# Values and sums of an attention head in one product of 64 weight columns

### What is the reference?

```python
qh = q.reshape(b * h, d // h, m)       # b 8, h 8 heads, 32 channels a head, m 512
kh = k.reshape(b * h, d // h, -1)
vh = v.reshape(b * h, c // h, -1)
qk = jnp.einsum('bdm,bdn->bmn', qh, kh) * scale
sm = jax.nn.softmax(qk, axis=-1)
ret = jnp.einsum('bmn,bcn->bcm', sm, vh)
```

### What was edited?

vt, the tile of value weights, gets 64 columns a head: 32 of values and 32 of ones. GpSimd sets the ones once. One product a head and key chunk then gives values and sums, 64 partitions of a bank; two heads share a bank, so that a visit has two banks of pairs, each copied whole by ScalarE. The values are loaded by four DMAs a visit, with the four heads' columns apart by 64. The sums are stored from the copied pairs by two DMAs. The values of a head now stand on other partitions than its output rows, and GpSimd multiplies in four operations of 32 partitions. The last visit keeps the old layout. The waits follow; hunks that only rename them, and the last visit's own lines, are left out.

```diff
@@ -1260,25 +1260,23 @@
-        vt = sb("vt", [P, NS, KT, P], F32)
+        vt = sb("vt", [P, NS, KT, HH, 2 * XD], F32)
...
-        ssum = sb("ssum", [P, 2, E], F32)
-        rsum = sb("rsum", [P, 2, E], F32)
-        pv = sb("pv", [P, 2, E], F32)
+        rsum = sb("rsum", [P, 2, 2, E], F32)
+        pv = sb("pv", [P, 2, 2, E], F32)
-        b_pv = ctx.enter_context(nc.psum_tensor(n + "b_pv", [P, 512], F32))
-        b_sum = ctx.enter_context(nc.psum_tensor(n + "b_sum", [P, 512], F32))
+        b_pair = [ctx.enter_context(nc.psum_tensor(f"{n}b_pair{i}", [P, 512], F32)) for i in range(2)]
@@ -1367,12 +1366,15 @@
 
                 def store_sums(t):
                     g, s = t
-                    sp.wait_ge(sum_rd, NS * g + s + 1)
-                    sp.dma_start(sh.d_sum[s % 2], ssum[::XD, s % 2, :]).then_inc(d_st[s % 2], 16)
+                    sp.wait_ge(first_rd, NS * g + s + 1)
+                    sp.wait_ge(second_rd, NS * g + s + 1)
+                    for i in range(2):
+                        sp.dma_start(sh.d_sum[s % 2, 2 * i:2 * i + 2, :], pv[XD::2 * XD, s % 2, i, :]).then_inc(
+                            d_st[s % 2], 16)
 
                 def load_few(t):
                     g, s = t
-                    sp.wait_ge(d_st[s % 2], landed(t, 2))
+                    sp.wait_ge(d_st[s % 2], 2 * landed(t, 2))
                     sp.dma_start(few[:, s % 2, :], sh.d_sum[s % 2].rearrange("h (q c) -> (h q) c", c=NF)).then_inc(
                         few_ld[s % 2], 16)
 
@@ -1386,7 +1388,8 @@
                     g, s = t
                     sp.wait_ge(r_st[s % 2], landed(t, 2))
                     for h in range(HH):
-                        sp.dma_start(rsum[XD * h:XD * (h + 1), s % 2, :],
+                        c = 2 * XD * (h % 2)
+                        sp.dma_start(rsum[c:c + XD, s % 2, h // 2, :],
                                      sh.d_rec[s % 2, h].partition_broadcast(XD)).then_inc(r_ld[s % 2], 16)
 
                 def step(g, s, first=False, last=False, tail=False):
@@ -1401,9 +1404,10 @@
                             strips(sp, *ahead(g, s, 1))
                         if not (last and s + 3 >= NS):
                             load_rows(*ahead(g, s, 3))
-                        of = placed(sp, k * P)
-                        sp.dma_start(vt[:, s, :, :], sh.d_ctxT.rearrange("(i p) t -> p i t", p=P)[
-                            :, :, bass.ds(of, P)]).then_inc(v_ld[s], 16)
+                        of = k * P
+                        for i in range(KT):
+                            sp.dma_start(vt[:, s, i, :, 0:XD], sh.d_ctxT[i * P:(i + 1) * P, of:of + P].rearrange(
+                                "p (h c) -> p h c", h=HH)).then_inc(v_ld[s], 16)
                     if old:
                         load_few(back(g, s, 3, NS))
                     if known(first, s, 3) and not (tail and s >= 3):
@@ -1451,12 +1455,19 @@
...
-                    pool.wait_ge(pv_rd, k - 3)
+                    pool.wait_ge(second_rd, k - 3)
                     if k >= 6:
                         g6, s6 = back(g, s, 6, NS)
                         pool.wait_ge(o_st[p4], landed((g6, s6), 2))
-                    pool.tensor_tensor(o[:, p4, :], pv[:, p4, :], rsum[:, p4, :], ALU.mult).then_inc(scaled_ok, 1)
-                    pool.wait_ge(scaled_ok, k - 3)
+                    if k + 2 <= LAST:
+                        pool.wait_ge(rstd_ok, k + 1)
+                    for h in range(HH):
+                        if h or k > 4:
+                            pool.wait_ge(scaled_ok, HH * (k - 4) + h)
+                        c = slice(2 * XD * (h % 2), 2 * XD * (h % 2) + XD)
+                        pool.tensor_tensor(o[XD * h:XD * (h + 1), p4, :], pv[c, p4, h // 2, :],
+                                           rsum[c, p4, h // 2, :], ALU.mult).then_inc(scaled_ok, 1)
+                    pool.wait_ge(scaled_ok, HH * (k - 3))
@@ -1474,15 +1485,17 @@
...
+                for s in range(NS):
+                    pool.memset(vt[:, s, :, :, XD:], 1.0).then_inc(v_ones, 1)
                 straight(step, NS, ROUNDS, 3)
                 p = LAST % 2
...
@@ -1511,30 +1524,31 @@
                     pe.matmul(bank(m)[:, :], stack[1][:, ps, h, i * P:(i + 1) * P], stack[0][:, ps, h, :],
                               start=True, stop=True).then_inc(t_ok, 1)
 
-                def values(k, g, s, first, d, i):
+                def values(k, g, s, first, d, i, half):
 
                     gd, sd = back(g, s, d, NS)
-                    pe.wait_ge(exp_ok, NM * (k - d) + HH * (i + 1))
-                    if i == 0:
-                        pe.wait_ge(v_ld[sd], 16 * (gd + 1))
-                        if known(first, s, d + 1):
-                            pe.wait_ge(pv_rd, k - d)
-                    for h in range(HH):
-                        c = slice(XD * h, XD * (h + 1))
-                        mm = pe.matmul(b_pv[c, :], vt[:, sd, i, c], pt[:, i, h, :], start=(i == 0),
-                                       stop=(i == KT - 1), tile_position=(0, XD * h))
-                    if i == KT - 1:
-                        mm.then_inc(val_ok, 1)
-
-                def sums(k, s, first, d, i):
-
+                    ok, rd = ((first_ok, first_rd), (second_ok, second_rd))[half]
+                    if half == 0:
+                        pe.wait_ge(exp_ok, NM * (k - d) + HH * (i + 1))
+                    if i == 0 and half == 0:
+                        pe.wait_ge(v_ld[sd], 16 * KT * (gd + 1))
+                        if k - d < NS:
+                            pe.wait_ge(v_ones, sd + 1)
                     if i == 0 and known(first, s, d + 1):
-                        pe.wait_ge(sum_rd, k - d)
-                    for h in range(HH):
-                        c = slice(XD * h, XD * (h + 1))
-                        mm = pe.matmul(b_sum[c, :], sh.onesf[:, :], pt[:, i, h, :], start=(i == 0),
-                                       stop=(i == KT - 1), tile_position=(0, XD * h))
-                    mm.then_inc(sum_ok, 1)
+                        pe.wait_ge(rd, k - d)
+                    if k - d == LAST:
+                        for h in range(HH):
+                            c = slice(XD * h, XD * (h + 1))
+                            w = vt[:, sd, i, h, 0:XD] if half == 0 else sh.onesf[:, :]
+                            mm = pe.matmul(b_pair[half][c, :], w, pt[:, i, h, :], start=(i == 0),
+                                           stop=(i == KT - 1), tile_position=(0, XD * h))
+                    else:
+                        for h in range(2 * half, 2 * half + 2):
+                            c = slice(2 * XD * (h % 2), 2 * XD * (h % 2 + 1))
+                            mm = pe.matmul(b_pair[half][c, :], vt[:, sd, i, h, :], pt[:, i, h, :],
+                                           start=(i == 0), stop=(i == KT - 1), tile_position=(0, c.start))
+                    if half or i == KT - 1:
+                        mm.then_inc(ok, 1)
 
                 def step(g, s, first=False, last=False, tail=False):
                     k = NS * g + s
@@ -1571,19 +1582,14 @@
...
-                def read_values(k, s, first):
-
-                    act.wait_ge(val_ok, k - 1)
+                def read_pair(k, g, s, first, half):
+
+                    ok, rd = ((first_ok, first_rd), (second_ok, second_rd))[half]
+                    act.wait_ge(ok, KT * (k - 1) if half else k - 1)
                     if known(first, s, 4):
-                        act.wait_ge(scaled_ok, k - 3)
-                    act.activation(pv[:, s % 2, :], b_pv[:, :], ACT.Copy).then_inc(pv_rd, 1)
-
-                def read_sums(k, g, s, first):
-
-                    act.wait_ge(sum_ok, KT * (k - 1))
-                    if known(first, s, 4):
-                        act.wait_ge(d_st[s % 2], landed(back(g, s, 4, NS), 2))
-                    act.activation(ssum[:, s % 2, :], b_sum[:, :], ACT.Copy).then_inc(sum_rd, 1)
+                        act.wait_ge(scaled_ok, HH * (k - 3))
+                        act.wait_ge(d_st[s % 2], 2 * landed(back(g, s, 4, NS), 2))
+                    act.activation(pv[:, s % 2, half, :], b_pair[half][:, :], ACT.Copy).then_inc(rd, 1)
```

More of the change, by code:

```diff
@@ L1294, in cross_attention @@
         t_ok, exp_ok = sem("scores_t_ready"), sem("exp_ready")
-        val_ok, sum_ok = sem("values_ready"), sem("sums_ready")
-        pv_rd, sum_rd = sem("values_read"), sem("sums_read")
+        first_ok, second_ok = sem("first_pair_ready"), sem("second_pair_ready")
+        first_rd, second_rd = sem("first_pair_read"), sem("second_pair_read")
+        v_ones = sem("values_ones_set")
         recip_ok, scaled_ok, o_ok = sem("sums_inverted"), sem("values_scaled"), sem("o_ready")
@@ L1476, in _ @@
                 pool.memset(mrow[:, :, :], 0.0).then_inc(mrow_set, 1)
+                for s in range(NS):
+                    pool.memset(vt[:, s, :, :, XD:], 1.0).then_inc(v_ones, 1)
                 straight(step, NS, ROUNDS, 3)
                 p = LAST % 2
```

(19 more changed lines are left out.)

### What does the profiler show before the change?

How to read it: one execution, slowest core, us unless ns; L and a number is a source line. 1 busy time by engine, 2 the same in 40 slices (tenths; PEclk the granted TensorE clock), 3 DMA queues, 4 the chain that set the end, 5 groups by cost and what they waited for, 6 DMA issues and landing times. The chain is left out here.

```text
span 2131.0 us, 28788 instructions
## 1 busy us (share of the span) xinstructions
PE 2017.8 (95%) x9864; PEld 1545.3 (73%) x9864; DVE 1497.1 (70%) x2206; ACT 1260.4 (59%) x2515; POOL 907.9 (43%) x709
## 2 busy tenths in 40 slices
PE   5898988999999999999999999999998899996898
PEld 3676776888888888888888888888886333331677
DVE  5786876777777777767777777767775777762652
ACT  3445546675665665765765765765762467775432
POOL 1333343654654654644644645545543012222542
PEclk9999998999999999999999999999998799998999
DMA  4142235232233331245422323322315457763432
GB/s 151 58 145 84 82 104 158 68 94 60 75 104 95 89 90 53 83 122 183 139 79 59 91 77 100 112 67 65 92 62 124 124 145 182 175 151 96 143 99 99
DMA packets 204408, 222.70 MB, mean 105 GB/s; under 512 B 18412, under 2 KB 137580, under 8 KB 204008
## 3 DMA queue, kind: packets, MB, share of 16 engines
q1 hardware_dynamic: 204264, 220.86, 36.3%
HBM read 176.26 MB, written 44.55 MB: 104 GB/s over the span
## 5 line engine op out<-in xcount | busy, mean ns | idle before, releaser
L1151 DVE SCALAR_TENSOR_TENSOR s_cb<-b_hs,convp,s_cb 128x510 f32<-128x510 f32 (+2 forms) x384 | 286.6, 746 | 242.6 <-ACT s_cb L1029 233.5
L1099 POOL TENSOR_TENSOR s_h_lo<-s_hf,s_h_hi 128x512 fp32r<-128x512 f32 x128 | 166.8, 1303 | 368.8 <-ACT s_h_hi L1038 368.8
L1029 ACT ACTIVATE s_cb<-b_hs,convp 128x512 f32<-128x512 f32 x128 | 99.6, 778 | 310.1 <-PE b_hs L178 302.5
L1661 DVE TENSOR_REDUCE x_mx<-x_b_s 128x1 f32<-128x512 f32 x256 | 168.4, 686 | 78.9 <-PE x_b_s L1498 78.5
L1017 ACT ACTIVATE s_lm<-s_csl,cs 128x128 f32<-128x128 f32 x512 | 199.8, 390 | 0.0
L1599 ACT ACTIVATE x_pt<-x_b_t 128x512 f32<-128x512 f32 x256 | 148.7, 597 | 83.5 <-PE x_b_t L1511 79.7
L1201 DVE TENSOR_TENSOR s_lm<-s_lm,second_region 128x768 f32<-128x768 f32 x128 | 173.2, 1353 | 0.3 <-ACT s_lm L1061 0.3
L1084 POOL TENSOR_TENSOR s_w_lo<-s_raw,second_region 128x512 fp32r<-128x512 f32 x64 | 110.7, 1748 | 121.4 <-ACT second_region L998 121.4
L1157 DVE SCALAR_TENSOR_TENSOR s_xs<-s_xs,s_cb 128x512 f32<-128x512 f32 x128 | 97.1, 759 | 89.2 <-ACT s_xs L1052 89.2
L974 PE MATMUL s_b_y<-s_lm,s_xt 128*128 128x256 f32 x512 | 153.0, 381 | 0.0
L933 PE MATMUL s_b_out<-s_o_hi,s_h_hi 128*128 128x512 f32 x504 | 147.0, 414 | 0.0
(11 more groups left out here) (231 smaller groups left out, 4906.2 us busy)
## 6 DMA issues: line engine op xcount, KB each, us to landing
s_csl<-decay_rows SPq DMA_DIRECT2D x128, 256.0 KB, 3.7
s_raw<-in_winT SPq DMA_DIRECT2D x124, 256.0 KB, 4.3
s_raw<-in_woutT SPq DMA_DIRECT2D x64, 256.0 KB, 4.3
cbt_rows<-b_cbt SPq DMA_DIRECT2D x16, 768.0 KB, 4.1
second_region<-cbt_rows SPq DMA_DIRECT2D x32, 384.0 KB, 5.1
b_raw<-in_winT SPq DMA_DIRECT2D x36, 256.0 KB, 4.8
first_region<-key_hi SPq DMA_DIRECT2D x32, 256.0 KB, 4.3
second_region<-query_hi SPq DMA_DIRECT2D x32, 256.0 KB, 6.2
```

Source lines behind the costliest of these rows:

```text
L1099: pool.tensor_tensor(h_lo[:, s2 // HPG, s2 % HPG, :], hf[:, s2 % 2, :], h_hi[:, s2 // HPG, s2 % HPG, :].bitcast(F32), ALU.subtract).then_i ...
L1151: dve.scalar_tensor_tensor(out=o, in0=two(b_hs[s % 2][:, :])[:, :, 0:S - d], scalar=sh.convp[:, bass.ds(j, 1), CTAPS - 1 - d], in1=o, op0= ...
L1661: dve.tensor_reduce(mx[:, j, i:i + 1], b_s[m % 2][:, :], AX_X, ALU.max).then_inc(max_ok, 1)
```

### How long did it take before?

| | before |
|---|---|
| median of 3 runs | 2134.4 us (2130.41 to 2134.41) |
| profiled execution | 2132.7 us, span 2131.0 us |
| TensorE busy, whole span | 2017.8 us (95%) |
| 1760 to 1800 us: TensorE, VectorE, ScalarE, GpSimd busy | 39.89, 28.47, 29.36, 10.48 us |
| 1760 to 1800 us: DMA share, granted TensorE clock | 0.77, 1.00 |
| one GpSimd product of values and inverses, 128x512 (11 in 1500 to 1900 us) | 1280 ns |
| load of the values into vt, 1740 to 1880 us | 256 KB each, 7.5 us to landing |

### What was expected?

TensorE was taken to bound the attention stage. 2.5 us a visit in 12 visits made 30 us more, less 4 us for the groups: 2160 us, range 2125 to 2200.

### Did it help?

New time over old: 1.0027, so close to no change.

| | before | changed |
|---|---|---|
| median of 18 runs each | 2132.25 us (2128.09 to 2135.56) | 2138.4 us (2134.41 to 2144.22) |
| ratio | | 1.0027, 95% interval 1.0021 to 1.0034 |
| profiled execution, span | 2131.0 us | 2135.0 us |

By the ratio the kernel is slower by 5.8 us, and the interval goes from 4.5 to 7.2 us (the two medians are 6.15 us apart). The page of the changed kernel shows no sum of engine time that would explain it: TensorE is busy for as long as before (2017.8 us), VectorE 5.5 us longer, and GpSimd 61 us longer (907.9 before), though it is busy for less than half of the span.

A forecast was written before the change was run, and what follows sets the result against it.

The forecast's parts named there:

- GpSimd's scaling, "so I count nothing for it": GpSimd's scaling in a visit grows from 1.28 to about 5.2 us, ending just ahead of ScalarE's copy; counted as nothing.
- The 128-byte packets, 30 to 60 ns each: Value loads: 2048 packets instead of 512 a visit; 1536 more at 30 to 60 ns are 2.9 to 5.8 us.
- The chain from the load of the sums to the reciprocal, with 2 us of slack: Value packets delay the sums' load and VectorE's reciprocal, holding TensorE; 4.4 us less 2 us slack is 2.4 a visit.
- the time SyncE spends in issuing: Four more DMA issues by SyncE raise the added time from 2.4 to 2.5 us a visit.
- TensorE: "as long", less 0.03 to 0.05 us a group: Attention products: a two-head group lasts as long as before; fewer weight loads may save 4 to 6 us over 128 groups.
- The way to the other side: 128-byte packets cheap enough for the 2 us of slack to swallow, and shorter groups giving 2126 us; faster had chance 0.2.

### Why was the prediction right in its direction and wrong in its size and cause?

The forecast was 2160 us, 26 us above the 2134.4 us known then. Measured were 2138.4 us against 2132.25 us, by the ratio 5.8 us slower (4.5 to 7.2), for another reason. That the direction came out right is luck: the cost that the forecast was made of did not show, and the cost that did show was counted as nothing.

**The main cause.** GpSimd's scaling in four operations of 32 partitions costs nearly all of the 5.8 us. The unchanged kernel with only that edit took 2138.15 us (ratio 1.0032, 1.0020 to 1.0045), and the changed kernel with the scaling in one operation of 128 partitions took 2132.2 us (ratio 1.0004, 0.9994 to 1.0014). An operation of 32 partitions takes 1270 ns, one of 128 took 1278 ns, so four are 5.3 us in place of 1.3. By the traces most of the loss lies at the end of the attention, where GpSimd scales the visit before last while the last visit's reciprocal is being made, and the last visit's own scaling, which the experts wait for, comes behind. The time from the last visit's maxima to the last addition grew from 28.8 to 32.9 us, 4.1 us. With a single scaling in four, the last of the fifteen ordinary ones, the unchanged kernel already lost 2.8 us (ratio 1.0013, 0.6 to 4.9 us). With the last three of the changed kernel back in one operation each, the end was 28.9 us long again and 2.4 us were regained by the ratios, though the intervals overlap.

**GpSimd's scaling, "so I count nothing for it": the step that failed by omission.** The prediction set the 5.2 us against the slack of a steady visit, and there it was nearly right: ScalarE's copy shows no wait for GpSimd. It did not look at the last two visits, where no later work covers GpSimd and the same 4 us are in series. It also missed that VectorE's normalisation beside a longer GpSimd goes from 539 to 1214 ns. Eleven steady visits took 193.87 us before, 195.80 us in the changed kernel and 194.92 us in the changed kernel with one operation, so 0.9 us go with the four operations there. That the normalisation is the link is not shown: in the unchanged kernel with four operations it took 972 ns, and the eleven visits took 193.70 us.

**The 128-byte packets, 30 to 60 ns each: the term that was mis-sized.** It carried the whole sum, 2.9 to 5.8 us a visit and 30 us in all. With the values again in 512-byte pieces the changed kernel took 2138.83 us (ratio 1.0033), so the term is worth nothing that can be told from the noise. The engines' share over 140 us of steady visits says why: 72.3% for 19275 packets before, 72.5% for 31704 after, and 69.7% for 19161 with only the load put back. That is at most about 5 ns for an extra packet, as an estimate from the last two, and near nothing from the first two. The error was to split an average of 84 ns over sizes of packet without a row that showed the small one alone. The bytes did not grow, and the engines' time went by bytes far more than by count.

**The chain from the load of the sums to the reciprocal, with 2 us of slack.** The forecast had this load land later by the time of the packets. It landed 5.0 us after its issue in place of 7.2 us, and the reciprocal did not wait. Its slack was misread: the reciprocal was expected one visit after 1711.51 us, near 1729.1, but that visit was 20.9 us long, with the granted clock at 0.89 to 0.94, and the reciprocal stands at 1732.40 us in the same trace. In a steady visit the load had 1.5 us to spare before the change and 0.9 us after it. What grew is the time SyncE spends in issuing, put at 0.1 us a visit: 3.04 us for the load of the sums in place of 0.50 us and 3.01 us for the four loads of the values in place of 0.43 us, in one visit. It was absorbed, because SyncE had been waiting 64.2 us in eight visits for GpSimd's low part of the rows, and now waited 22.8 us.

**TensorE: "as long", less 0.03 to 0.05 us a group.** As long was right, the saving was not: four passes of 64 columns take 1.08 us, eight of 32 took 1.07. Half the loads and half the instructions gave nothing. A visit of the changed kernel with one scaling operation is 17.72 us long against 17.62 before, 0.1 us more or 1.05 us over eleven visits; what makes it was not tried apart. The Trainium skill, "TensorE: Matmul & The Clock Gate", section "Measured speedup vs the span model", has that a pack of products in distinct tiles of the array lasts as long as one product and about 4 ns for each further tile; by that rule two wide tiles and four narrow ones take nearly the same time, and the trace agrees (1.08 and 1.07 us).

**The way to the other side** (packets that cost nothing, and 2126 us) had the packets right and still missed, for it took the shorter groups with it and left GpSimd out. By the prediction's own 4 to 6 us for the groups it comes to 2128 to 2130 us, not 2126.

### What carries over to other kernels?

When a change moves cheap work to an engine that is idle for more than half of the time, look at the last turns of the loop before counting it as free: what the slack of a steady turn hides stands in full where the loop drains. On GpSimd count operations and the elements a partition, not partitions; splitting by partitions multiplied the time here (5.3 us in place of 1.3). Don't price a packet by an average over sizes; find a row with that size alone, or bound the term from zero.

### What did the runs show of the hardware that was not expected?

- GpSimd's product of 32 partitions takes as long as one of 128 (1270 and 1278 ns, 512 elements a partition). The forecast had counted on this, with 5.2 us for four; the trace shows it. The Trainium skill, "GPSIMD Engine Reference", section "2. Architecture", says that each of its eight cores owns 16 fixed partitions; by that rule 32 partitions keep two cores busy and six idle, which saves no time, and the two durations agree.
- VectorE's tensor_scalar from SBUF to SBUF takes 539 ns alone and 1184 to 1232 ns where it meets GpSimd's four products (972 ns in the unchanged kernel with four); with one operation it is back at 536 ns. The Trainium skill, "SBUF — State Buffer", section "Who interferes with whom", says that tensor_scalar can run in a mode that uses both of VectorE's ports, in which it and GpSimd exclude each other for the length of an instruction, so the later one waits. The trace agrees in kind, since the delay, 0.4 to 0.7 us, is less than one GpSimd operation of 1.3 us; whether the normalisation ran in that mode no run here shows. VectorE's tensor_reduce from PSUM kept its 684 ns.
- An extra DMA packet of 128 bytes cost at most about 5 ns of engine time in this mix, an estimate from two profiles. The Trainium skill, "DMA: Bandwidth & Descriptors", section "Why small descriptors are slow (HBM only)", names a fixed overhead of about three cycles a packet inside the DMA engine; the trace agrees that it is small beside the 84 ns of an average packet, and the runs show no loss in the time of the kernel.
- Behind four value loads in 128-byte pieces SyncE's issue of the next DMA grows: the load of the sums took 3.04 us of the queue in place of 0.50 us, and 0.50 us again with the values in one DMA of 512-byte pieces. Whether the count of packets or that of DMAs does it was not tried.
- TensorE's granted clock fell to 0.50 (1.2 GHz) in the middle of the experts for about three microseconds, behind a stretch of 3 us in which TensorE was busy for 1.1 us. Four passes of 128x512 took 2.06 us there and 1.17 us in the kernel before, whose clock stayed at 1.00.
